# Layer 1's last product: its edge bits from stored, already turned labels instead of transposes of its own

## The diff under test

The turned labels `lt` of stage 1 are stored to a new DRAM tensor `lt_d`, one store of 256 KB per row block, issued on the same queue between the loads of the adjacency. In stage 3 they are read back four row blocks ahead. One VectorE operation ORs each label's two bits into the edge, and four shift-and-AND operations of 512 words make the slab. The nibbles, the transposes and the copies of stage 3 go. Since stage 3 no longer needs the bits of all columns in SBUF, `join_halves` goes too: each 1 MB of the second half is loaded over the first half's once VectorE has made the last piece from that.

```diff
+    lt_d = nc.dram_tensor("lt_d", (T, P, UW // 2), u16, kind="Internal").ap()
...
+            def store_lt(r, par):
+                sp.wait_ge(lt_ready, r + 1)
+                passed(sp, "sp")
+                sp.dma_start(lt_d[r], lt[:, par, :]).then_inc(lt_stored[par], 16)
...
                 for k in range(U):
                     sp.wait_ge(a_ready, U * r + k + 1)
                     passed(sp, "sp")
-                    if not last:
-                        load_adj(r + 1, CONV[k])
+                    load_adj(r + 1, CONV[k])
+                    if k == 2 and not first:
+                        store_lt(r - 1, 1 - par)
...
+            for k in range(NPC):
+                sp.wait_ge(piece_ready, NPC * (G // 2 - 1) + k + 1)
+                load_bits(1, k)
+
+            def load_lt(r, slot, first):
+                if not first:
+                    sp.wait_ge(edges_ready, r - RING + 1)
+                passed(sp, "sp")
+                sp.dma_start(lt4[:, slot, :], lt_d[r]).then_inc(lt_loaded[slot], 16)
...
                 if not fresh:
                     act.wait_ge(masks_ready, U * r - U)
+                    act.wait_ge(lt_stored[par], 8 * (r - par))
                 act.activation(lt[:, par, :], tp_u16[par], ACT.Copy).then_inc(lt_ready, 1)
...
-            def join_halves(k):
-
-                dst = bits[:, k * PI:(k + 1) * PI, :]
...
             def slabs(ib, s, r, fresh=False):
-                dve.wait_ge(wt_ready, ib + 1)
+
+                dve.wait_ge(lt_loaded[r], 16 * ((ib - r) // RING) + 16 if fresh else 4 * (ib - r) + 16)
+                if not fresh:
+                    dve.wait_ge(slab_ready, ib - 1)
+                dve.scalar_tensor_tensor(edge_w[:, s, :], lt4_w[:, r, :], 1, lt4_w[:, r, :],
+                                         ALU.logical_shift_right, ALU.bitwise_or).then_inc(edges_ready, 1)
+                dve.wait_ge(edges_ready, ib + 1)
                 if not fresh:
                     dve.wait_ge(rows_done, ib - RING + 1)
-                for g in range(G):
-                    last = dve.tensor_scalar(slab_w[:, r, g, :], wt_w[:, s, g // 4, :], 6 - g % 4, BIT,
-                                             ALU.logical_shift_left, ALU.bitwise_and)
+                for k in range(U):
+                    last = bit_to_sign(slab_w[:, r, k, :], edge_w[:, s, :], 2 * k)
                 last.then_inc(slab_ready, 1)
...
-            def turn_bits(ib, s, fresh=False):
-                pe.wait_ge(nib_ready, ib + 1)
-                if not fresh:
-                    pe.wait_ge(wt_ready, ib - 1)
-                for t in range(4):
-                    last = pe.transpose(bank[6 + s][:, t * P:(t + 1) * P], nib_f[:, s, t * P:(t + 1) * P],
-                                        identf[:, :])
-                last.then_inc(wt_turned, 1)
```

More of the change, by code:

```diff
@@ L36, in build @@
     BIT, BIT_F8 = 0x40404040, 2.0
-    EVEN_BITS, ODD_BITS = 0x55555555, 0xAAAAAAAA
     CONV = (0, 2, 1, 3)
@@ L68, in build @@
         piece = f2_region[:, :].bitcast(fp8).rearrange("p (r t q w h) -> p r t q w h", r=RING, t=PI, q=TH, h=HL)
-        slab_w = f2_region[:, :].bitcast(u32).rearrange("p (r g j) -> p r g j", r=RING, g=G)
+        slab_w = f2_region[:, :].bitcast(u32).rearrange("p (r u j) -> p r u j", r=RING, u=U)
         slab = f2_region[:, :].bitcast(fp8).rearrange("p (r q i h) -> p r q i h", r=RING, i=P, h=HL)
@@ L103, in build @@
         wide_f = [misc[:, 4096 * k:4096 * (k + 1)].bitcast(fp32).rearrange("p (t c) -> p t c", t=BT) for k in range(3)]
[L104 to L109, removed]
+        lt4 = misc[:, 12288:20480].bitcast(u16).rearrange("p (r j) -> p r j", r=RING)
+        lt4_w = misc[:, 12288:20480].bitcast(u32).rearrange("p (r j) -> p r j", r=RING)
+        edge_w = misc[:, 20480:24576].bitcast(u32).rearrange("p (s j) -> p s j", s=2)
         ones, fT, w1s, fQ = prep[0:1, 0:P], prep[0:T, P:2 * P], prep[:, 2 * P:4 * P], prep[0:FC, 4 * P:8 * P]
@@ L173, in build @@
         bits_loaded = [sem(f"bits_loaded{k}") for k in range(NPC)]
-        other_loaded = [sem(f"other_loaded{k}") for k in range(2)]
-        piece_ready, piece_used, halves_step = sem("piece_ready"), sem("piece_used"), sem("halves_step")
+        lt_stored = [sem(f"lt_stored{k}") for k in range(2)]
+        lt_loaded = [sem(f"lt_loaded{k}") for k in range(RING)]
+        piece_ready, piece_used, edges_ready = sem("piece_ready"), sem("piece_used"), sem("edges_ready")
         lo_ready, spec_step, e_arg_ready, e_ready, zh2_ready, z2_ready = map(sem, (
             "lo_ready", "spec_step", "e_arg_ready", "e_ready", "zh2_ready", "z2_ready"))
-        nib_ready, wt_turned, wt_ready, slab_ready = map(sem, ("nib_ready", "wt_turned", "wt_ready", "slab_ready"))
+        slab_ready = sem("slab_ready")
         rows_done, lo3_ready, fin3, sd3_ready = map(sem, ("rows_done", "lo3_ready", "fin3", "sd3_ready"))
@@ L235, in store_x1, with row_block @@
                 sp.dma_start(x1_d[ib], x1[:, par, :]).then_inc(x1_stored[par], 16)
-            def row_block(r, par, last, early):
+            def store_lt(r, par):
+                sp.wait_ge(lt_ready, r + 1)
+                passed(sp, "sp")
+                sp.dma_start(lt_d[r], lt[:, par, :]).then_inc(lt_stored[par], 16)
+            def row_block(r, par, first, early):
                 for k in range(U):
@@ L251, in _ @@
                 load_xt(par, par)
-            row_block(0, 0, False, True)
+            row_block(0, 0, True, True)
             row_block(1, 1, False, True)
@@ L259, in _ @@
             row_block(T - 2, 0, False, False)
-            for k in range(U):
-                sp.wait_ge(a_ready, U * (T - 1) + k + 1)
+            store_lt(T - 2, 0)
+            sp.wait_ge(a_ready, U * T)
             for k in range(RING):
@@ L271, in _, with load_bits @@
             load_xt(T - 1, 1)
+            store_lt(T - 1, 1)
             sp.wait_ge(multiplied, UN)
             sp.wait_ge(aq_stored, 16 * T)
-            def load_bits(k):
-                sp.dma_start(bits_b[:, k * PI:(k + 1) * PI, :], aq_half[0, :, k * PI:(k + 1) * PI, :]
+            def load_bits(h, k):
+                sp.dma_start(bits_b[:, k * PI:(k + 1) * PI, :], aq_half[h, :, k * PI:(k + 1) * PI, :]
                              ).then_inc(bits_loaded[k], 16)
-            def load_other(k):
-                sp.dma_start(other_b[k % 2], aq_half[1, :, k * PI:(k + 1) * PI, :]).then_inc(other_loaded[k % 2], 16)
             for k in range(RING, NPC):
-                load_bits(k)
+                load_bits(0, k)
             for k in range(RING):
-                load_bits(k)
+                load_bits(0, k)
             for par in range(2):
                 store_x1(T - 2 + par, par)
-            sp.wait_ge(masks_ready, UN)
[L290 to L294, removed]
+            for k in range(NPC):
[6 more added lines that the diff above has]
+                sp.dma_start(lt4[:, slot, :], lt_d[r]).then_inc(lt_loaded[slot], 16)
+            for par in range(2):
+                sp.wait_ge(lt_stored[par], 16 * (T // 2))
+            sp.wait_ge(masks_ready, UN)
+            for r in range(RING):
+                load_lt(r, r, True)
             for h in range(2):
@@ L313, in _ @@
                 load_x1(k, k, True)
[L314 to L319, removed]
+            with sp.Fori(0, T // RING - 1) as q:
+                for r in range(RING):
+                    load_lt(RING * q + r + RING, r, False)
+                    out_store(RING * q + r, r % 2)
+                    load_x1(RING * q + r + 2, r % 2, False)
+            for r in range(RING):
+                out_store(T - RING + r, r % 2)
+                if r < 2:
+                    load_x1(T - 2 + r, r, False)
             for par in range(2):
@@ L502, in group @@
                                ).then_inc(z2_ready, 1)
-            def bits_out(ib, s, fresh=False):
-                act.wait_ge(wt_turned, ib + 1)
-                if not fresh:
-                    act.wait_ge(slab_ready, ib - 1)
-                act.activation(wt[:, s, :], bank[6 + s][:, :].bitcast(u16), ACT.Copy).then_inc(wt_ready, 1)
-            for n in range(G - 1):
+            for n in range(G):
                 group(n, n % 2, n == 0)
-            for s in range(2):
-                bits_out(s, s, True)
-            group(G - 1, 1, False)
             def finish(ib, s):
@@ L521, in finish @@
                 act.activation(sd[:, :], mv[:, 1:2], ACT.Sqrt, bias=eps[:, :]).then_inc(sd3_ready, 1)
-            with act.Fori(0, T // 2 - 1) as q:
+            with act.Fori(0, T // 2) as q:
                 for s in range(2):
-                    bits_out(2 * q + s + 2, s)
                     finish(2 * q + s, s)
-            for s in range(2):
-                finish(T - 2 + s, s)
         @block.vector
@@ L746, in piece @@
                     dve.wait_ge(bits_loaded[k], 16)
-                elif n >= G // 2:
-                    dve.wait_ge(halves_step, 2 * k + 2)
+                elif n == G // 2:
```

(36 more changed lines are left out.)

## What the kernel has to compute

```python
# layer 0; N = 8192 nodes, 128 channels, adj is 0/1 in float32 (256 MB)
in_fts = inlayer2 @ W1.T
logits = adj * ((in_fts @ w2 + b2)[:, None] + (in_fts @ w3 + b3)[None, :])
coefs = softmax(leaky_relu(logits, 0.01) - 1e9 * (1 - (adj > 0)), axis=1)
x = layernorm(x + coefs @ x)
# layer 1; the same adj plays the part of the eigenvectors
spec = adj.T @ (x * mass[:, None])
coef = (exp(-evals0[:, None] * t[0])[:, None, :]
        * exp(-evals1[:, None] * t[1])[None, :, :]).reshape(N, 128)
x = layernorm(x + adj @ (coef * spec))
```

## The kernel as it stood

| what | value |
|---|---|
| time, median of 3 (lowest to highest) | 1992.36 us (1992.34 to 1993.23) |
| the profiled execution, its span | 1995.41 us, 1993.6 us |
| TensorE (PE) busy | 1932.3 us, 97% |
| VectorE (DVE), ScalarE (ACT) busy | 1343.4 us, 893.9 us |
| chain that ended last: PE's share | 95% |
| of it products of stages 1, 2, 3 (L1002, L1054, L1070) | 45%, 23%, 22% |
| VectorE, one shift and AND of 128x512 uint32 (L642) | 419 ns |
| VectorE, one shift and OR of two operands, 128x512 uint32 (L615) | 749 ns |
| VectorE, one part of a slab, 128x256 uint32 (L875), eight per row block | 286 ns |
| `aq_d` store of 256 KB, issue to landing, median | 3.4 us |
| one adjacency load of 1 MB, issue to landing, median | 6.9 us |

### Its profile

One profiled execution on the slowest core, in us unless ns is written; L12 is line 12 of the kernel. 1 busy time (PEld: TensorE's weight loads), 2 busy tenths in 40 slices (PEclk: granted clock), 3 DMA queues, 4 the chain that ended last, 5 costly groups with the idle time before them and its releaser, 6 DMA issues.

```text
span 1993.6 us, 46668 instructions
## 1 busy us (share of the span) xinstructions
PE 1932.3 (97%) x17104; PEld 1697.3 (85%) x17104; DVE 1343.4 (67%) x3046; ACT 893.9 (45%) x1038; POOL 117.8 (6%) x206
## 2 busy tenths in 40 slices
PE   8479999999999999999999999999999999999999
PEld 4368888888888888888888888888888999999998
DVE  5889999999999999999973235522324554454453
ACT  0566766776766767667640100000003333333332
POOL 0001111111111111111110000000000000000000
PEclk9789999999999999999999999999999999999999
DMA  8568889888898888988966002100000000000000
GB/s 301 200 232 318 305 309 312 312 309 314 306 315 307 313 316 300 321 310 305 321 210 215 1 1 75 57 1 1 1 1 10 19 16 18 18 18 16 18 18 17
DMA packets 108828, 336.91 MB, mean 169 GB/s; under 512 B 10176, under 2 KB 63616, under 8 KB 76000
## 3 DMA queue, kind: packets, MB, share of 16 engines
q1 hardware_dynamic: 108464, 335.72, 48.0%
q0 software_dynamic: 160, 0.20, 0.1%
q10 hardware_dynamic: 144, 0.10, 0.1%
HBM read 310.71 MB, written 25.17 MB: 168 GB/s over the span
## 4 chain that ended last, share of the span: by engine, by line
PE 95%; DVE 3%; ACT 1%; DMA 1%; issue 1%; SPq 0%; DVEq 0%; ACTq 0%
PE bank L1002 45%; PE bank L1054 23%; PE bank L1070 22%; PE bank L988 1%; PE bank L1030 1%; PE bank L956 1%; DVE z_region L599 1%; DVE misc L593 1%; DMA z_region<-in_in2T 1%; DVE misc L607 0%; ACT misc L390 0%; PE bank L966 0%; DVE misc L615 0%; DVE misc L642 0%; ACT z_region L377 0%
## 5 line engine op out<-in xcount | busy, mean ns | idle before, releaser
L1002 PE MATMUL bank<-z_region,misc 128*128 128x258 f16 x8192 | 936.0, 275 | 19.2 <-DVE misc L642 14.0
L1002 PEld LDWEIGHTS bank<-z_region,misc 128*128 128x128 fp8e4 x8192 | 804.6, 98 | 139.4 <-issue 14.7
L390 ACT ACTIVATE misc<-stage_region 128x2048 uint8<-128x2048 f32 x252 | 474.1, 1905 | 104.6 <-DVE misc L630 85.8
L1070 PE MATMUL bank<-stage_region,f_region 128*128 128x256 f16 x4096 | 459.1, 273 | 0.0
L1054 PE MATMUL bank<-y_region,f_region 128*128 128x256 f16 x4096 | 449.3, 273 | 3.9 <-DVE misc L844 2.2
L1054 PEld LDWEIGHTS bank<-y_region,f_region 128*128 128x128 fp8e4 x4096 | 401.5, 98 | 51.5 <-issue 4.4
L1070 PEld LDWEIGHTS bank<-stage_region,f_region 128*128 128x128 fp8e4 x4096 | 401.8, 98 | 46.6
L607 DVE TENSOR_SCALAR misc<-f_region,nf 128x4096 uint8<-128x4096 f32 x128 | 300.3, 2346 | 0.0
L642 DVE TENSOR_SCALAR misc<-misc 128x512 uint32<-128x512 uint32 x448 | 172.1, 419 | 21.0 <-issue 12.7
L492 ACT ACTIVATE misc<-bank 128x256 f32<-128x256 f32 x32 | 9.7, 388 | 349.5 <-PE bank L1054 349.5
L875 DVE TENSOR_SCALAR f_region<-misc 128x256 uint32<-128x256 uint32 x512 | 109.1, 286 | 73.4 <-ACT misc L508 73.3
(11 more groups left out here) (102 smaller groups left out, 1145.6 us busy)
## 6 DMA issues: line engine op xcount, KB each, us to landing
stage_region<-in_adj SPq DMA_DIRECT2D x256, 1024.0 KB, 6.9
aq_d<-misc SPq DMA_DIRECT2D x64, 256.0 KB, 3.4
z_region<-in_in2T SPq DMA_DIRECT2D x8, 1024.0 KB, 16.4
z_region<-aq_d SPq DMA_DIRECT2D x8, 1024.0 KB, 12.5
misc<-aq_d SPq DMA_DIRECT2D x8, 1024.0 KB, 5.4
y_region<-in_x SPq DMA_DIRECT2D x4, 1024.0 KB, 17.5
xt<-in_x SPq DMA_DIRECT2D x64, 64.0 KB, 2.7
x_d<-x SPq DMA_DIRECT2D x64, 64.0 KB, 3.0
```

The lines of the kernel that those rows point to most:

```text
L390: act.activation(a[:, SLOT[k], :], stage[:, k, :], ACT.Copy, scale=float(3 << 2 * k)).then_inc(a_ready, 1)
L1002: last = pe.matmul(acc(par, m), m_8[:, m, k % 2, i // HL, :, i % HL], z[:, t, m, :], start=(t == 0), stop=(t == T - 1))
L1070: last = pe.matmul(bank[4 + s][:, 0:2 * C], slab[:, r, t // HL, :, t % HL], z2[:, t, :], start=(t == 0), stop=(t == T - 1))
```

## Expected

TensorE was taken to bound all three stages. Gains of 28 (transposes) + 3 + 1.5 (hand-over) + 1 (joining) = 33.5 us, with 0.5 us allowed for the stores, led to 1959 us, range 1952 to 1969.

## On the chip

The kernel now needs 1.7% less time.

The kernel takes 1957.88 us after the change (four executions, 1956.58 to 1959.78) against 1992.35 us before: 34.5 us less, ratio 0.9827 with a 95% interval of 0.981 to 0.9844. The forecast was 1959 us within 1952 to 1969.

A forecast was written before the change was run, and what follows sets the result against it.

The forecast's parts named there:

- the transposes left TensorE's queue: Stage 3: four transposes per row block hold TensorE 0.44 us of a 7.42 us period; 64 sets go, 28 us won.
- the hand-over into the last product: Start of stage 3: 3 us of 4.6 us idle time and 1.5 us of the slow 64 products counted as won.
- the joining: Halfway through stage 2: its end may return another 1 us or so.
- The stores: Stage 1: 64 x 0.26 MB more raises the DMA share from 88% to about 93%, fitting behind TensorE; 0.5 us allowed.
- The strongest way to the other side: Stage 1 held at 310 GB/s: row blocks 0.85 us longer, 61 times, about 2011 us; chance of slower by over 0.2%: 0.05.

## Review

### Why the prediction was right, and where a term was off

**The main cause: the transposes left TensorE's queue.** The prediction took 0.44 us for the four fp32 transposes of a row block, times 64, 28 us, on the ground that TensorE's products and transposes in the last product stood without a gap. That step held. With four transposes per row block put back into the changed kernel, turning a constant that nobody reads, the kernel took 1984.89 us against 1957.88 us: 27.0 of the 34.5 us saved, 0.42 us a set. Neither the copies of ScalarE nor the nibbles and narrower slab operations of VectorE were needed to bring the time back. One transpose lasts 275 ns in the mean (median 273 ns) in the kernel before, and four of them moved the next product by 0.44 us: the cost is the spacing in the queue, not the duration of one. The Trainium skill, "TensorE: Matmul & The Clock Gate", section "Part 4: PE-mode transpose", gives about 275 ns for a 128x128 bf16 transpose in one kernel's context, and says that the output goes to PSUM, so that a copy, there one of VectorE, must follow. The trace agrees for these fp32 transposes, as a duration (275 ns) and as a chain (1.0 us of copy behind each set, here on ScalarE); as a price per transpose 0.11 us is what was measured here.

**The step that was mis-sized: the hand-over into the last product.** The prediction counted 3 of the 4.6 us of idle time and 1.5 of the 1.84 us by which the next 64 products were slow, since TensorE would still wait for the bank of row block 0. It didn't wait at all: 266 products passed there in 29.23 us. The slab of row block 2 was ready by 1514.99 us, without a turn and a copy ahead of it, and that bank was read from 1519.25 to 1519.85 us, while products of row block 1 still ran. With the order of the nibbles and transposes changed alone, in the kernel before, the time fell by 7.2 us, from 1993.39 us on the same chip to 1986.22 us, and the idle time was gone. The wait was thus a matter of order: behind 112 products came transposes, a table load of 1.28 us and a copy on ScalarE, slab, normalisation and the next nibbles, one after the other. The 4.6 and 1.84 us also leave out the transposes in between, which took 0.91 us instead of 0.44 at the same low clock (0.50 from 1525 to 1530 us). By the starts of the instructions the hand-over lost 7.1 us: from the 16 products at 1520.53 us to the second set of transposes behind them, at 1536.78 us, it took 16.25 us, where 16 products and one period of 7.42 us make 9.2 us. The term is about 7 us, not 4.5.

**The step that was wrong: the joining.** The prediction gave 1 us to the end of the joining, halfway through the middle product, and named no row for it. TensorE has a gap there, of 2.15 us before and 2.23 us after the change. With the joining's two operations per 1 MB put back alone the kernel took 1956.75 us, and the gap was 2.14 us. The view of waits puts these gaps down to a VectorE operation that ended just before, and not one of the joining. TensorE didn't need that operation either: with the transposes put back it went on at 1279.40 us, and the operation ended at 1279.59 us. In three of the runs, with the transposes put back, with the hand-over mended and with each label stored twice, the same gap is 1.7 to 1.8 us and is put down to "issue", time in which the profile shows nothing that the engine waited for. What makes this gap stays open.

**The stores: they fit, and no cost shows.** 0.5 us was allowed for 64 stores of 0.26 MB. With them the DMA engines' share was 0.93 at 328 GB/s, as worked out ahead, and from 200 to 950 us TensorE did 6711 matmuls as before. The strongest way to the other side, a stage held at its old 310 GB/s, thus didn't come about. With each label stored twice the share was 0.97 at 345 GB/s, 26 matmuls fewer fell in that stretch, and ScalarE waited 16.3 us for stores: the room was there, and one more store per row block nearly uses it up. Divided by their shares (0.88 before, 0.93 after, 0.97 with each label stored twice), the three rates make 352 to 356 GB/s at a full share, an estimate. The Trainium skill, "DMA: Bandwidth & Descriptors", section "Where 436 GB/s comes from", states about 358 GB/s as the HBM limit of one core, which binds transfers between HBM and SBUF. The 345 GB/s lie below it, and no run here shows the limit itself.

By the two runs the parts are 27.0 us for the transposes and 7.2 us for the hand-over, 34.2 us; measured 34.5 us. That the forecast of 33 us came so close is in part luck: the hand-over was some 2.5 us too low, the 1 us for the joining made up for a part of that, the 0.5 us of cost for the stores didn't show, and the moment at which the last product begins differs by 4.5 us over the six traces.

### What to carry to other kernels

Where one engine runs without a gap, work that leaves its queue is worth its spacing there, read from the starts of the instructions on either side; storing an intermediate that an earlier stage had already made paid here, where the DMA engines had room in both stages (0.93 and 0.19 of their time with the new transfers). Look also at the hand-over between stages: a chain that is hidden in the steady state can stand open for the first blocks, and 7 us of this gain were to be had by moving three statements. A releaser that a wait list names is to be tested, as by putting that work back alone, before a gain is booked on it.

### What the hardware showed that was not expected

TensorE's clock did not fall in the same way behind similar gaps. In the middle of stage 2 the kernels before and after had gaps of 2.15 and 2.23 us, and from 1270 to 1310 us a granted clock of 0.96 and 332 matmuls; from 1283 to 1285 us it was 0.50. The kernel with the joining's work put back had a gap of 2.14 us at nearly the same place, a granted clock of 1.00 and 348 matmuls, about 1.7 us more work in the same time. The three kernels with gaps of 1.7 to 1.8 us kept 1.00 too. Between products that otherwise ran at the higher level (2.4 GHz) a stretch at the lower one (1.2 GHz) thus came in some executions and not in others; what decided it stays open. It may be part of the spread of 3.2 us among the four executions after, of which only the longest has a trace.

Two stores of the same size landed at different times: 256 KB of `aq_d` took 3.7 us from issue to landing in the median, 256 KB of `lt_d` 7.5 us, in the same stage after the change. The latter are issued just behind a load of 1 MB on the same queue. Only ScalarE's copy of the label two row blocks later needs them landed, and from 200 to 950 us no wait of ScalarE is put down to a store, so the 7.5 us cost nothing that shows.
